# A causal attention stage rewritten from four pair-by-pair passes to one stream of 24 units

**Profiler page.** The page is one execution under the profiler, slowest core; times in us unless marked ns, Lnnn a source line. Parts: engine busy times, 40 slices in busy tenths (PEclk is TensorE's granted clock), DMA queues, the critical chain, the costliest instruction groups (busy, mean ns, idle before and its releaser), DMA issues.

```text
span 1000.4 us, 14977 instructions
## 1 busy us (share of the span) xinstructions
PE 905.5 (91%) x5408; PEld 721.6 (72%) x5408; DVE 475.3 (48%) x1025; ACT 460.7 (46%) x927; POOL 179.9 (18%) x257
## 2 busy tenths in 40 slices
PE   2889889879889899999988899999999989998998
PEld 1765766766676577867776667997699859885898
DVE  4788687596686734342344564016400551045101
ACT  5776567368358534222433344334424332434423
POOL 3040040022000013230410034003400250004100
PEclk9899979879879989975779999999999999999999
DMA  6010000000000010000100020000000000000000
GB/s 184 1 36 2 1 25 10 0 10 21 0 1 1 2 35 10 22 22 10 32 3 8 13 99 1 1 1 16 0 0 0 16 0 0 0 16 1 1 1 16
DMA packets 12707, 15.44 MB, mean 15 GB/s; under 512 B 5312, under 2 KB 10560, under 8 KB 12544
## 3 DMA queue, kind: packets, MB, share of 16 engines
q1 hardware_dynamic: 10656, 9.46, 3.1%
q0 software_dynamic: 2016, 5.51, 1.9%
HBM read 13.39 MB, written 1.57 MB: 15 GB/s over the span
## 4 chain that ended last, share of the span: by engine, by line
PE 72%; DVE 16%; issue 6%; ACT 3%; DMA 1%; SPq 0%; POOL 0%; DVEq 0%; ACTq 0%; POOLq 0%
PE ps L217 20%; PE ps L1346 12%; PE ps L1274 6%; PE ps L1086 4%; PE ps L1361 4%; DVE area L269 4%; PE ps L1167 3%; PE ps L1009 3%; PE ps L989 3%; PE ps L1216 2%; PE ps L969 2%; DVE room L573 1%; PE ps L1126 1%; PE ps L1214 1%; DVE dstat L702 1%
## 5 line engine op out<-in xcount | busy, mean ns | idle before, releaser
L217 PE MATMUL ps<-xs,ws 128*128 128x512 f32 x460 | 135.3, 445 | 18.0 <-DVE xs L496 13.3
L1346 PE MATMUL ps<-area 128*128 128x192 f32 x768 | 127.4, 326 | 0.0
L1346 PEld LDWEIGHTS ps<-area 128*128 128x128 f32 x768 | 124.8, 190 | 2.0 <-issue 0.5
L217 PEld LDWEIGHTS ps<-xs,ws 128*128 128x128 f32 x460 | 94.7, 214 | 40.9 <-DVE xs L496 10.9
L217 PE MATMUL ps<-ws,wx 128*128 128x512 f32 x480 | 116.1, 397 | 1.3 <-DVE ws L723 1.3
L217 PEld LDWEIGHTS ps<-ws,wx 128*128 128x128 f32 x480 | 89.2, 188 | 22.8 <-DVE ws L723 3.0
L937 ACT ACTIVATE area<-ps,bcol 128x512 f32<-128x512 f32 x96 | 65.7, 689 | 86.6 <-PE ps L217 86.6
L734 DVE TENSOR_TENSOR area<-ps,area 128x384 f32<-128x384 f32 x32 | 17.9, 558 | 177.8 <-PE ps L1346 177.8
L842 ACT ACTIVATE area<-ps,nm 112x196 f32<-112x196 f32 (+1 forms) x240 | 85.7, 441 | 32.9 <-DVE nm L604 32.9
L604 DVE TENSOR_REDUCE nm<-ps 112x4 f32<-112x784 f32 (+1 forms) x72 | 63.0, 876 | 38.2 <-PE ps L989 29.0
L408 POOL TENSOR_TENSOR area<-area,dstat 128x512 f32<-128x512 f32 x32 | 32.9, 1040 | 261.4 <-DVE dstat L699 261.4
(11 more groups left out here) (161 smaller groups left out, 1461.7 us busy)
## 6 DMA issues: line engine op xcount, KB each, us to landing
stage<-in_wall POOLq DMA_DIRECT2D x42, 128.0 KB, 2.4
area<-in_w2e SPq DMA_DIRECT2D x1, 2304.0 KB, 8.3
out<-xres SPq DMA_DIRECT2D x4, 384.0 KB, 2.6
xres<-in_x SPq DMA_DIRECT2D x1, 1152.0 KB, 6.8
area<-in_wall SPq DMA_DIRECT2D x2, 512.0 KB, 6.3
area<-in_w2a SPq DMA_DIRECT2D x1, 576.0 KB, 3.7
room<-in_rel SPq DMA_DIRECT2D x4, 128.0 KB, 5.3
xres<-in_x SPq DMA_DIRECT2D x1, 384.0 KB, 3.1
```

What stands on the lines that cost most here:

```text
L217: last = mm(out_, l, r, start=n == 0, stop=n == len(pairs) - 1)
L1346: last = mm(ps[:, 4 + b, s * D:s * D + D], hTd[:, m, b * T + s * P:b * T + s * P + P], w2x[:, e * MC + m, :], start=m == 0, stop=m == MC - 1)
```

**Starting point.**

| | before |
|---|---|
| median of 3 runs | 999.86 us (999.25 to 1000.78) |
| the profiled execution | 1002.06 us, span 1000.4 us, mean granted TensorE clock 0.934 |
| PE (matmul) busy | 905.5 us, 91% of the span |
| PEld (weight load) busy | 721.6 us, 72% |
| DVE (VectorE) busy | 475.3 us, 48% |
| ACT (ScalarE) busy | 460.7 us, 46% |
| POOL (GpSimd) busy | 179.9 us, 18% |

**Computes.**

```python
def _L1_attn_ref(inputs, W_qkv, b_qkv, W_out, b_out):
    B, S, D = inputs.shape                      # 8, 256, 192
    qkv = inputs @ W_qkv + b_qkv                # inputs: layer norm of the stream
    q, k, v = jnp.split(qkv, 3, axis=2)
    q, k, v = (split_heads(q), split_heads(k), split_heads(v))
    attn = jnp.einsum('bhsd,bhtd->bhst', q, k) * scale
    causal = jnp.tril(jnp.ones((S, S), dtype=bool))
    attn = jnp.where(causal[None, None], attn, -jnp.inf)
    attn = jax.nn.softmax(attn, axis=-1)
    out = jnp.einsum('bhst,bhtd->bhsd', attn, v)
    out = out.transpose(0, 2, 1, 3).reshape(B, S, D)
    return out @ W_out + b_out

t = t + _L1_attn_ref(_ln_t(t), ...)
t = t + _L1_ffn_ref(_ln_t(t), ...)
```

**Change tried.** The loop over pairs is unrolled into one stream of 24 units (`CUNITS`), numbered through the pairs, with the same lookahead of two units for scores. Queries, keys and values get two sets of buffers and lie behind the MLP stage's buffers instead of on them. The next pair's query and key products go one by one between units 2 and 3 of a pair, its values before units 4 and 5, and the output projection is done by image instead of by pair: the first image's in units 4 and 5, the second's in units 1 and 3 of the next pair. All of these share banks 6 and 7; the weighted values use bank 5 alone instead of 5 and 6, and each waits for the division of the one before. The front's transposes go through banks 7 and 6, and ScalarE writes the high part straight into `xs`, so the two casts of VectorE's `front_split` go. ScalarE copies both parts of the turned output. The first pair's query and key products no longer wait for the last residual of stage B, and stage D's first matmuls no longer wait for the last residual of stage C. The arithmetic is the same.

```diff
@@ -144,7 +144,11 @@
         (hT, w2l) = views([(MC, N), (MC, D)])
-        (cqk, cq2, cv, cp, cpt, co) = views([(2, N), (2, N), (NT, AH, AD + 1), (2, 3 * P), (2, 3 * P), (NT, D)])
+        CAT = MC * N + MC * D
+        (_, cqk, cq2, cv, _, cp, cpt, co) = views([
+            (CAT,), (2, 2, N), (2, 2, N), (2 * NT, AH, AD + 1), (376,), (2, 3 * P), (2, 3 * P), (NT, D)])
+        CU = 2 * AH
+        CUNITS = PAIRS * CU
@@ -634,52 +638,88 @@
             loop(dve, body_b)
-            dve.wait_ge(b_res, 1 + 2 * PAIRS)
             V.memset(cv.rearrange("p a b c -> p (a b c)"), 1.0).then_inc(setup_dve, 1)
             dve.wait_ge(setup_dve, 4)
-            def body_c(it, nxt):
...
-            loop(dve, body_c)
+            def front_low(f, used):
+                for s_, v_ in used:
+                    dve.wait_ge(s_, v_)
+                dve.wait_ge(ln_xt, 2 * f + 1)
+                V.tensor_tensor(xs[:, 1, 0:N], ps[:, 7, :], xs[:, 0, 0:N].bitcast(F32), ALU.subtract).then_inc(ln_hi, 1)
+                dve.wait_ge(ln_xt, 2 * f + 2)
+                V.tensor_tensor(xs[R1:P, 2, 0:N], ps[R1:P, 6, :], xs[R1:P, 2, 0:N].bitcast(F32), ALU.subtract)\
+                    .then_inc(ln_split, 1)
+            def values_out(j, b, bank):
+                dve.wait_ge(c_v, 2 * j + b + 1)
+                for t in range(2):
+                    last = V.tensor_tensor(cv[:, j % 2 * NT + 2 * b + t, :, 0:AD],
+                                           ps[:, bank, t * D:t * D + D].rearrange("p (h c) -> p h c", c=AD),
+                                           brow[:, 1, :].rearrange("p (h c) -> p h c", c=AD), ALU.add)
+                last.then_inc(c_ve, 1)
+            def maxima(w):
...
+            def normal(w):
+                it, u = divmod(w, CU)
+                b, h = divmod(u, AH)
+                dve.wait_ge(c_o, w + 1)
+                if it and h == 0:
+                    dve.wait_ge(o_tr, 2 * it + b - 1)
+                po = ps[:, 5, 0:2 * (AD + 1)].rearrange("p (t c) -> p t c", c=AD + 1)
+                V.reciprocal(rs[:, w % 2, 0:2], po[:, :, AD]).then_inc(c_own, 1)
+                dve.wait_ge(c_own, w + 1)
+                V.tensor_tensor(co[:, 2 * b:2 * b + 2, AD * h:AD * h + AD], po[:, :, 0:AD],
+                                rs[:, w % 2, 0:2].unsqueeze(2).broadcast_to([P, 2, AD]), ALU.mult).then_inc(c_on, 1)
+            def image_residual(it, b):
+                dve.wait_ge(o_proj, 2 * (PAIRS + it) + b + 2)
+                rows = xres[:, it * NT + 2 * b:it * NT + 2 * b + 2, :]
+                V.tensor_tensor(rows, ps[:, 7, 0:2 * D].rearrange("p (t d) -> p t d", d=D), rows, ALU.add)\
+                    .then_inc(o_res, 1)
+            def front_of(j):
...
+            front_stats(*front_of(1))
+            for b in range(2):
+                values_out(0, b, 3 + b)
+            for w in range(2):
+                maxima(w)
+            front_scale(*front_of(1), range(0, NT))
+            for w in range(CUNITS):
+                it, u = divmod(w, CU)
+                if w + 2 < CUNITS:
+                    maxima(w + 2)
+                if u == 2 and it + 2 <= PAIRS:
+                    front_stats(*front_of(it + 2))
+                if u >= 4 and it + 1 < PAIRS:
+                    values_out(it + 1, u - 4, 6)
+                if u >= 4 and it + 2 <= PAIRS:
+                    front_scale(*front_of(it + 2), range(2 * u - 8, 2 * u - 6))
+                if w:
+                    normal(w - 1)
+                if u == (1 if it == 0 else 0):
+                    front_low(2 * PAIRS + it + 1, [(c_v, 2 * it + 2)])
+                if u == 3 and it:
+                    image_residual(it - 1, 1)
+                if u == 5:
+                    image_residual(it, 0)
+            normal(CUNITS - 1)
+            image_residual(PAIRS - 1, 1)
             def body_d(it, nxt):
@@ -861,39 +901,82 @@
             loop(act, body_b)
-            def body_c(it, nxt):
...
-            loop(act, body_c)
+            def keys_out(j, k, bank):
+                act.wait_ge(c_qk, 3 * j + k + 1)
+                if j >= 2:
+                    act.wait_ge(c_s, CU * (j - 1))
+                if k == 0:
+                    A.activation(cqk[:, j % 2, 0, :], ps[:, bank, :], ACT.Identity, scale=AD ** -0.5,
+                                 bias=bcol[:, CQB:CQB + 1]).then_inc(c_qt, 1)
+                elif k == 1:
+                    A.activation(cqk[:, j % 2, 1, :], ps[:, bank, :], ACT.Identity, bias=bcol[:, CKB:CKB + 1])\
+                        .then_inc(c_qt, 1)
+                else:
+                    A.activation(cq2[0:AD, j % 2, 0, :], ps[0:AD, bank, :], ACT.Identity, scale=AD ** -0.5,
+                                 bias=bcol[0:AD, CQB + 1:CQB + 2])
+                    A.activation(cq2[0:AD, j % 2, 1, :], ps[AD:P, bank, :], ACT.Identity, bias=bcol[AD:P, CKB + 1:CKB + 2])\
+                        .then_inc(c_qt, 1)
+            def exponentials(w):
...
+            def turned_out(w):
+                act.wait_ge(c_t, w + 1)
+                if w >= 2:
+                    act.wait_ge(c_o, w - 1)
+                A.activation(cpt[:, w % 2, :], ps[:, 3 + w % 2, 0:3 * P], ACT.Copy).then_inc(c_pt, 1)
+            def front_high(f, k, last_v):
+                if k == 0:
+                    act.wait_ge(c_v, last_v)
+                act.wait_ge(ln_tr, 2 * f + k + 1)
+                A.activation(xs[:, 2 * k, 0:N], ps[:, 7 - k, :], ACT.Copy).then_inc(ln_xt, 1)
+            def image_out(it, b):
+                act.wait_ge(o_tr, 2 * it + b + 1)
+                if it:
+                    act.wait_ge(o_proj, 2 * (PAIRS + it - 1) + b + 2)
+                A.activation(ot0[:, T * b:T * b + T], ps[:, 7, 0:T], ACT.Copy)
+                A.activation(ot1[0:R1, T * b:T * b + T], ps[0:R1, 7, T:2 * T], ACT.Copy).then_inc(o_ta, 1)
+            for k in range(3):
+                keys_out(0, k, (6, 7, 2)[k])
+            exponentials(0)
+            for w in range(CUNITS):
+                it, u = divmod(w, CU)
+                turn, more = u == (1 if it == 0 else 0), it + 1 < PAIRS
+                if w + 1 < CUNITS:
+                    exponentials(w + 1)
+                if turn:
+                    front_high(2 * PAIRS + it + 1, 0, 2 * it + 2)
+                if more and u in (2, 3):
+                    keys_out(it + 1, 2 * u - 4, 6)
+                turned_out(w)
+                if turn:
+                    front_high(2 * PAIRS + it + 1, 1, 2 * it + 2)
+                if more and u == 2:
+                    keys_out(it + 1, 1, 7)
+                if u == 1 and it:
+                    image_out(it - 1, 1)
+                if u == 4:
+                    image_out(it, 0)
+            image_out(PAIRS - 1, 1)
             def body_d(it, nxt):
                 for s in range(ST + 4):
                     if s < ST and s % 2 == 0:
@@ -1174,94 +1257,167 @@
+            def keys(j, k, bank):
+                product(ps[:, bank, :], (CA + k * P, CA + k * P + P), xcols(0, N)).then_inc(c_qk, 1)
+            def image_values(b, bank):
+                for t in range(2):
+                    at = (2 * b + t) * P
+                    last = product(ps[:, bank, t * D:t * D + D], (CAV, CAV + D), xcols(at, at + P), True)
+                last.then_inc(c_v, 1)
+            def scores(w):
...
+            def turning(w):
+                if w < 2:
+                    pe.wait_ge(c_ve, w + 1)
+                else:
+                    pe.wait_ge(c_pt, w - 1)
+                pe.wait_ge(c_p, w + 1)
+                for k in range(3):
+                    last = tr(ps[:, 3 + w % 2, k * P:k * P + P], cp[:, w % 2, k * P:k * P + P], ident[:])
+                last.then_inc(c_t, 1)
+            def values_c(w):
+                it, u = divmod(w, CU)
+                b, h = divmod(u, AH)
+                if u == 0:
+                    pe.wait_ge(c_ve, 2 * it + 2)
+                pe.wait_ge(c_pt, w + 1)
+                if w:
+                    pe.wait_ge(c_on, w)
+                bank, v0 = ps[:, 5, :], it % 2 * NT + 2 * b
+                mm(bank[:, 0:AD + 1], cpt[:, w % 2, 0:P], cv[:, v0, h, :], start=True, stop=True)
+                mm(bank[:, AD + 1:2 * AD + 2], cpt[:, w % 2, P:2 * P], cv[:, v0, h, :], start=True, stop=False)
+                mm(bank[:, AD + 1:2 * AD + 2], cpt[:, w % 2, 2 * P:3 * P], cv[:, v0 + 1, h, :], start=False, stop=True)\
+                    .then_inc(c_o, 1)
+            def image_turn(it, b):
+                pe.wait_ge(c_on, CU * it + AH * b + AH)
+                for t in range(2):
+                    tr(ps[:, 7, t * P:t * P + P], co[:, 2 * b + t, 0:P], ident[:])
+                for t in range(2):
+                    last = tr(ps[0:R1, 7, T + t * P:T + t * P + P], co[:, 2 * b + t, P:D], ident[:])
+                last.then_inc(o_tr, 1)
+            def image_project(it, b):
+                pe.wait_ge(o_ta, 2 * it + b + 1)
+                for j in (2 * b, 2 * b + 1):
```

(142 more changed lines are left out.)

**Estimate beforehand.** TensorE was taken to bound stage C, with about 99 us of work at full clock in 141.84 us. Gains of 24 us from the clock and about 10 us of idle time sum to 34 us: 966 us, range 953 to 992.

**Effect.** The kernel now needs 4.2% less time.

The kernel took 960.64 us (median of 10 runs, 959.77 to 964.74) where the kernel before took 1002.07 us in the runs beside it (10 runs, 999.25 to 1008.66). The ratio is 0.9582, 95% interval 0.9558 to 0.9606.

A forecast was written before the change was run, and what follows sets the result against it.

The forecast's parts named there:

- What bounds the stage: Stage C, 141.84 us: TensorE bounds it, with about 25 us of work a pair, 99 us in all at full clock.
- lower level: TensorE's reduced clock in stage C, said to cost about 28 us (127.1 us busy less 99).
- That the gaps cause the falls: Stage C: idle gaps of TensorE, 3 to 5 us a pair, were taken to let its clock fall.
- How much of the clock comes back: Stage C: clock stays high in most of it, 4 of 28 us stay lost, a gain of 24 us.
- How much idle time stays: Stage C: of about 15 us TensorE idle, 4 to 6 us stay, a gain of about 10 us.
- A wait of VectorE for GpSimd's norm in the first pair: Stage C's first pair: GpSimd's 11 us of weight splitting stand ahead of a norm that VectorE then waits for.
- Two readings of the trace of before: Stage C: a 1.28 us table load behind each pair's turned output; VectorE and ScalarE busy 12 to 16 us a pair.
- The way to the other side: Stage C: one gap drops the clock, narrow matmuls never restore it; 1050 us, half a stage about 1000; slower 0.10.
- Sum: Whole kernel: 24 us from the clock and about 10 us of idle time, 34 us in all, giving 966 us.

**Why the prediction was right, and which steps of it missed.**

The main cause of the gain is that TensorE no longer idles between the pairs, which pays twice. Between the two profiled executions (spans 1000.40 and 960.40 us), 11.4 us of idle time go (14.74 to 3.36 us in the attention stage), and 29.5 us of busy time, all but about 1 us of it because the clock then stays at 1.00 (127.10 us busy to 97.58 for the same matmuls; mean granted clock 0.78 to 1.00). That the clock falls behind idle time is shown by runs; that each fall of the kernel before came so is not.

- **What bounds the stage: right.** The forecast took TensorE's work to be about 99 us at the full clock by multiplying busy time with clock, pair by pair. The stage after is 100.94 us with 97.58 busy at 1.00. The forecast's "lower level" is 0.50: so the clock reads from 440 to 472 and from 488 to 510 us of before.
- **That the gaps cause the falls: right in the changed kernel, in part open for the kernel before.** The forecast assumed it, since the trace of before had gaps in all four pairs and falls in three. With one gap of 1.65 to 1.80 us a pair put back into the changed kernel the clock fell behind three of four, and the stage was 20.3 us longer, 14.0 of them by the clock; with the same waits filled with transposes the clock stayed at 1.00 and the median went from 982.15 to 967.97 us. From the other side, the kernel before with fillers in its gaps took 983.13 us against 1003.78. But one of the three falls of the kernel before fits this badly. Busy time less busy time times clock is 15.8, 10.9 and 1.6 us in its first three pairs. The falls of the first and the third began within 3 us of gaps of 1.47 and 1.56 us; that of the second pair, 10.9 of the 28 us, began after 7.5 us in which TensorE never stopped, behind a gap of 0.87 us.
- **How much of the clock comes back: mis-sized.** The forecast left 4 of 28 us lost to the clock. None was lost: the clock was 1.00 in all of the stage, and the gain 29.5 us where 24 was written.
- **How much idle time stays: mis-sized a little.** 4 to 6 us were to stay at the start and in waits; 3.36 us stayed. The first pair has only one wait of 0.54 us; the other four, 0.68 to 0.74 us each, are the last pair's, which has no following pair to fill it.
- **A wait of VectorE for GpSimd's norm in the first pair: wrong.** In the first pair one norm did come late behind GpSimd's weight splitting (its input was there at 450.64 us, it was done at 455.85), but VectorE came to it only at 458.48 us. VectorE's waits in the stage are these, and none is for GpSimd:

```profile
DVE rs L681 <- PE ps L1317: 23.2, 20, 2.9
DVE nm L669 <- PE ps L1289: 10.6, 17, 0.9
DVE area L658 <- PE ps L221: 5.7, 8, 1.9
DVE xres L509 <- PE ps L1250: 1.9, 1, 1.9
DVE mv L464 <- DVE st L458: 0.6, 4, 0.2
DVE area L641 <- issue: 0.3, 1, 0.3
```

- **Two readings of the trace of before: off, without weight in the sum.** The 1.28 us table load was said to fall behind the turned output in each pair; it does in two of four (475.58 and 513.84 us). ScalarE was said to be busy 12 to 16 us a pair together with VectorE; ScalarE's own range is 10.84 to 12.61 us, which leaves it more room.
- **The way to the other side did not come.** It was that one gap drops the clock and the units' narrow matmuls never bring it back (65 to 256 columns each, where the wide products of queries and keys have 512). In the changed kernel the longest gap was 0.74 us and no fall came; with gaps put back each fall ended after about 7 to 14 us, and three of them cost 14.0 us, where that rival had all 99 us of work run at 0.50. The last of them ended in the last pair, where no wide products are left. There is something in that rival all the same: in the kernel before the two long falls, of about 34 and 24 us, lasted through the rest of their pairs' units and ended 4 to 6 us after the next wide products had begun. The clock read 0.50 in them, as the rival had it, but no profiled execution kept that for the whole stage. The rival's price was added up too low: 858.56 us of other stages and 198 us make 1056.6, where 1050 was written, and half a stage at that clock makes 1007, where 1000 was.
- **Sum.** 24 and 10 us were forecast, 29.5 and 11.4 came, and the other stages gave back 0.9 us: 966 us was written, 960.64 measured. How much is gained depends on the falls that the kernel before has in an execution: in 13 other runs it took 985.51 to 1007.82 us, 25 to 47 us more than the changed kernel's median.

What stays open: what brings a fall without a gap. One in the kernel before with its gaps filled came after 7 us without any idle time, among the closely following scores of a pair's start, and the one of the second pair of the kernel before came at the same place. Adding fillers there gave a run without a fall, which agrees with those scores as a second cause, but its median, 989.77 us, shows no gain. The shares of the single parts of the change (buffers, projection by image, products between units) were not tried one by one; writing out the loop alone left the idle time where it was (16.7 us).

**What to carry to other kernels.**

Where busy time on TensorE differs between equal passes, multiply it with the granted clock first: busy time less that product is what the lower clock costs, and it can be larger than the idle time that causes it (14.0 us for 6.9 here). Look for the gaps ahead of the fall, then for work of the next pass that can stand in them; if there is none, even matmuls whose result nobody reads can pay (983.13 against 1003.78 us), though real work pays more (960.64). Fillers are no sure remedy: with more of them among the scores the median was 989.77 us, and the kernel before was at times as fast (985.51 at best).

**What the hardware showed that was not expected.**

- Gaps of 1.65 to 1.80 us were enough for falls of about 7 to 14 us, behind three of four; gaps of 0.68 to 0.74 us, four of them within 8 us, brought none in the changed kernel. In the kernel before with its loop written out, the clock fell within three of four gaps of 1.56 or 1.57 us and was back after 3 to 4 us, under wide products.
- The falls are not the same in each execution. The kernel before ranged from 985.51 to 1007.82 us in 13 runs, the written-out one from 984.14 to 1002.37 us in four; the changed kernel, whose attention stage has no fall in the profiled execution, from 959.77 to 964.74 us in 10. Time goes with the clock: over the 13 runs the mean granted clock lay between 0.954 (985.51 us) and 0.925 (1007.82 us).
- In the kernel before, and in the same kernel with its gaps filled, a fall came with TensorE busy without a break for 7 us or more before it, so the profile's busy share alone does not tell whether the clock is safe.
